# GNN message layer on one core: W4 moved behind the segment sum to the epilogue, with the PSUM banks of z1, z3 and the sums assigned anew

### What does this kernel compute?

```python
def _L0_gnn_ref(x, edge_index, edge_attr, W1, b1, W2, b2, W3, b3, W4, b4):
    x_j = x[edge_index[0]]
    x_i = x[edge_index[1]]
    msg = jnp.concatenate([x_i, x_j - x_i], axis=-1)      # 64
    h = jax.nn.relu(msg @ W1 + b1)                        # 64
    h = jax.nn.relu(h @ W2 + b2)                          # 128
    h = jax.nn.relu(h @ W3 + b3)                          # 64
    m = h @ W4 + b4                                       # 32
    s = jax.ops.segment_sum(m, i_idx, num_segments=N_NODES)
    cnt = jax.ops.segment_sum(jnp.ones((m.shape[0],), m.dtype), i_idx, num_segments=N_NODES)
    return s / jnp.maximum(cnt, 1.0)[:, None]
...
h = jnp.maximum(_layernorm(x, axis=-1), 0.0)
x = x + _L0_gnn_ref(h, edge_index, ...)
```

### What was edited?

W4 is linear, so it commutes with the sum over edges. The matmul with W4, ScalarE's copy of seg into SBUF that fed it, and their two semaphores are taken out of the loop. VectorE adds seg (65 rows: 64 features and the count) from PSUM to acc, which now has 65 rows instead of 33; the epilogue's transposes become matmuls with W4. seg alternates between two banks of its own (1 and 5); z1 and z3 keep one bank each instead of two; bank 6 no longer holds y beside low_ps, so the waits on acc_done before the low_ps matmuls are gone, and the seg matmuls wait for the addition of two groups earlier. The pipeline is one step shorter for TensorE and ScalarE.

```diff
-        acc = big[0:DX, :]
+        acc = big[0:HX, :]
...
-                z1 = [bank[b][:, 0:HE] for b in range(2)]
+                z1 = bank[0][:, 0:HE]
                 z2 = banks[:, 2:4, 0:HE]
-                z3 = bank[4:6]
-                seg = [z3[b][0:HX, T * H3:T * H3 + W] for b in range(2)]
+                z3 = bank[4][:, 0:T * H3]
+                seg = [bank[b][0:HX, 0:W] for b in (1, 5)]
                 low_ps = bank[6][:, 0:3 * H1]
-                y = bank[6][0:DX, 256:256 + W]
...
@@ TensorE, step g @@
-                            unless_zero(pe, h3_ready, g - 3)
-                            nc.tensor.matmul(z3[b][:, 0:T * H3], ones_b[:], b_k[:].unsqueeze(1).to_broadcast([3, T, H3]), start=True, stop=False)
+                            unless_zero(pe, h3_ready, g - 2)
+                            nc.tensor.matmul(z3, ones_b[:], b_k[:].unsqueeze(1).to_broadcast([3, T, H3]), start=True, stop=False)
...
                             pe.wait_ge(h3_ready, g - 2)
+                            unless_zero(pe, acc_done, g - 4)
                             for j in range(T):
                                 last = nc.tensor.matmul(seg[b], h3[:, b, j, :], O[:, s, j, :],
...
-                        if live(g - 4):
-                            pe.wait_ge(segc_ready, g - 3)
-                            unless_zero(pe, acc_done, g - 4)
-                            unless_zero(pe, low_sum, lows(n))
-                            unless_zero(pe, back_cp, rounds_copied(g - 1))
-                            nc.tensor.matmul(y, w4[:], seg_sb[:], start=True, stop=True).then_inc(y_ready, 1)
                         if live(g):
-                            unless_zero(pe, h1_ready, g - 1)
+                            unless_zero(pe, h1_ready, g)
...
                             pe.wait_ge(back_cp, rounds_copied(g))
-                            pe.wait_ge(acc_done, g - 3)
                             for k in range(LB):
                                 last = nc.tensor.matmul(low_ps, S_oh[:, (v + 1) % 2, k, :], ...
...
@@ ScalarE, step g @@
-                        if live(g - 3):
-                            act.wait_ge(seg_ready, g - 2)
-                            unless_zero(act, y_ready, g - 3)
-                            nc.scalar.activation(seg_sb[:], seg[(u - 3) % 2], ACT.Copy).then_inc(segc_ready, 1)
...
@@ VectorE, step g @@
-                            dve.wait_ge(y_ready, g - 3)
+                            dve.wait_ge(seg_ready, g - 3)
...
-                            nc.vector.tensor_tensor(acc[:, bass.ds(first, W)], y, acc[:, bass.ds(first, W)],
+                            nc.vector.tensor_tensor(acc[:, bass.ds(first, W)], seg[u % 2], acc[:, bass.ds(first, W)],
                                                     ALU.add).then_inc(acc_done, 1)
...
@@ epilogue, TensorE @@
-                        last = nc.tensor.transpose(bank[b][0:NP, c * DX:(c + 1) * DX], part[:, b, c, :], ident[0:DX, 0:DX])
+                        last = nc.tensor.matmul(bank[b][0:NP, c * DX:(c + 1) * DX], part[:, b, c, :], w4[:], start=True, stop=True)
```

More of the change, by code:

```diff
@@ L332, in zero @@
                     sp.dma_start(acc[:, c:c + ZC].rearrange("p (a b) -> p a b", b=500),
-                                 zeros[0:DX, :].unsqueeze(1).to_broadcast([DX, ZC // 500, 500])).then_inc(acc_zero, 16)
+                                 zeros[:].unsqueeze(1).to_broadcast([HX, ZC // 500, 500])).then_inc(acc_zero, 16)
                 sp.wait_ge(rel_b, 1)
@@ L617, in build @@
                 h3 = fsb("h3", [P, 2, T, HX])
-                seg_sb = fsb("seg_sb", [HX, W])
                 word = fsb("word", [QP, S], i32)
@@ L648, in build @@
                 z1_ready, z2_ready, z3_ready, seg_ready = fsem("z1_ready"), fsem("z2_ready"), fsem("z3_ready"), fsem("seg_ready")
-                segc_ready, y_ready, turn_sp, turn_v = fsem("segc_ready"), fsem("y_mm"), fsem("turn_sp"), fsem("turn_v")
+                turn_sp, turn_v = fsem("turn_sp"), fsem("turn_v")
                 h1_ready, h2_ready, h3_ready, acc_done = fsem("h1_ready"), fsem("h2_ready"), fsem("h3_ready"), fsem("acc_done")
@@ L753, in step @@
                             pe.wait_ge(h2_ready, g - 1)
-                            unless_zero(pe, h3_ready, g - 3)
-                            nc.tensor.matmul(z3[b][:, 0:T * H3], ones_b[:], b_k[:].unsqueeze(1).to_broadcast([3, T, H3]), start=True, stop=False)
+                            unless_zero(pe, h3_ready, g - 2)
+                            nc.tensor.matmul(z3, ones_b[:], b_k[:].unsqueeze(1).to_broadcast([3, T, H3]), start=True, stop=False)
                             for j in range(T):
-                                last = nc.tensor.matmul(z3[b][:, j * H3:(j + 1) * H3], h2[:, b, j * P:(j + 1) * P], w3[:],
+                                last = nc.tensor.matmul(z3[:, j * H3:(j + 1) * H3], h2[:, b, j * P:(j + 1) * P], w3[:],
                                                         start=False, stop=(j == T - 1))
@@ L775, in step @@
                             last.then_inc(z2_ready, 1)
-                        if live(g - 4):
-                            pe.wait_ge(segc_ready, g - 3)
-                            unless_zero(pe, acc_done, g - 4)
-                            unless_zero(pe, low_sum, lows(n))
-                            unless_zero(pe, back_cp, rounds_copied(g - 1))
-                            nc.tensor.matmul(y, w4[:], seg_sb[:], start=True, stop=True).then_inc(y_ready, 1)
                         if live(g):
-                            b = u % 2
                             pe.wait_ge(ot_ready, n + 1)
                             pe.wait_ge(a_in[v], (n - v) * (16 // UV) + 16)
-                            unless_zero(pe, h1_ready, g - 1)
+                            unless_zero(pe, h1_ready, g)
                             for f in range(2):
-                                nc.tensor.matmul(z1[b][f * H1:(f + 1) * H1, :], A_w[:, v, :], OT[:, v % 2, h * GE + f * HE:h * GE + (f + 1) * HE],
+                                nc.tensor.matmul(z1[f * H1:(f + 1) * H1, :], A_w[:, v, :], OT[:, v % 2, h * GE + f * HE:h * GE + (f + 1) * HE],
                                                  start=True, stop=False, tile_position=(0, f * H1))
@@ L794, in step @@
                                 f, j = k % 2, k // 2
-                                last = nc.tensor.matmul(z1[b][f * H1:(f + 1) * H1, j * P:(j + 1) * P],
+                                last = nc.tensor.matmul(z1[f * H1:(f + 1) * H1, j * P:(j + 1) * P],
                                                         B_g[:, u, f * 2 + j, :], ident[:],
@@ L803, in step @@
                             unless_zero(pe, low_sum, lows(n))
-                            unless_zero(pe, acc_done, g - 3)
                             for k, j in enumerate(range(*ROUNDS[i])):
@@ L819, in step @@
                             last.then_inc(low_mm, 1)
-                    groups(pe, step, after=4)
+                    groups(pe, step, after=3)
                 @fblock.scalar
@@ L831, in step @@
                             unless_zero(act, seg_ready, g - 3)
-                            nc.scalar.activation(h3[:, b, :, 0:H3], z3[b][:, 0:T * H3].rearrange("p (j d) -> p j d", j=T),
+                            nc.scalar.activation(h3[:, b, :, 0:H3], z3.rearrange("p (j d) -> p j d", j=T),
                                                  ACT.Relu).then_inc(h3_ready, 1)
-                        if live(g - 3):
-                            act.wait_ge(seg_ready, g - 2)
-                            unless_zero(act, y_ready, g - 3)
-                            nc.scalar.activation(seg_sb[:], seg[(u - 3) % 2], ACT.Copy).then_inc(segc_ready, 1)
                         if live(g - 1):
@@ L846, in step @@
                             unless_zero(act, z2_ready, g - 1)
-                            nc.scalar.activation(h1[:, b, :], z1[b], ACT.Relu, bias=b1c[:]).then_inc(h1_ready, 1)
+                            nc.scalar.activation(h1[:, b, :], z1, ACT.Relu, bias=b1c[:]).then_inc(h1_ready, 1)
                             if live(g + U):
@@ L880, in step @@
                                                      ACT.Copy).then_inc(back_cp, 1)
-                    groups(act, step, after=3)
+                    groups(act, step, after=2)
                 @fblock.vector
@@ L1048, in build @@
                 s_one = gsb("s_one", [NP, HX])
-                s_oneT = gsb("s_oneT", [HX, NP])
-                one_T, one_y = gsem("one_T"), gsem("one_y")
                 g_turn, pad_ready = gsem("g_turn"), gsem("pad_ready")
@@ L1119, in _ @@
                         nc.tensor.transpose(bank[4][0:HX, 0:NP], s_one[:], ident[0:NP, 0:NP]).then_inc(one_tr, 1)
-                        pe.wait_ge(one_T, c + 1)
-                        nc.tensor.matmul(bank[5][0:DX, 0:NP], w4[:], s_oneT[:], start=True, stop=True).then_inc(one_y, 1)
                 @gblock.scalar
@@ L1176, in _ @@
                         dve.wait_ge(one_tr, c + 1)
```

(6 more changed lines are left out.)

### What does the profiler show before the change?

The page is one execution under the profiler, slowest core; times in us unless marked ns, Lnnn a source line. Parts: engine busy times, 40 slices in busy tenths (PEclk is TensorE's granted clock), DMA queues, the critical chain, the costliest instruction groups (busy, mean ns, idle before and its releaser), DMA issues. The chain is left out here.

```text
span 4073.9 us, 103952 instructions
## 1 busy us (share of the span) xinstructions
PE 3436.9 (84%) x34025; PEld 2728.6 (67%) x34025; DVE 2232.7 (55%) x3210; ACT 1384.9 (34%) x4098; POOL 2813.0 (69%) x2882
## 2 busy tenths in 40 slices
PE   3798888878888878888888888888888888888887
PEld 2576666666666667667767676676777767777676
DVE  6635555565555554555555555555555555555553
ACT  2233223322232223333333333333333333333334
POOL 6777766665565566777777777777777777777760
PEclk9869877887788888999999999999999999999998
DMA  6222211111121112222222222222222222222220
GB/s 169 55 47 45 42 40 36 40 36 35 37 41 36 35 36 41 47 46 46 46 46 46 46 45 46 46 46 46 45 46 46 46 46 46 46 46 46 46 45 22
DMA packets 329505, 188.43 MB, mean 46 GB/s; under 512 B 174158, under 2 KB 280183, under 8 KB 329067
## 3 DMA queue, kind: packets, MB, share of 16 engines
q0 software_dynamic: 91104, 93.41, 12.4%
q1 hardware_dynamic: 237329, 92.08, 9.9%
q10 hardware_dynamic: 884, 0.50, 0.0%
HBM read 172.29 MB, written 11.77 MB: 45 GB/s over the span
## 5 line engine op out<-in xcount | busy, mean ns | idle before, releaser
L164 POOL DMA_INDIRECT B_g<-B_tab,idx x2845 | 2790.6, 981 | 1136.2 <-issue 840.9
L991 DVE TENSOR_TENSOR big<-bank,big 33x42 f32 x806 | 156.5, 194 | 1531.1 <-PE bank L781 1055.4
L817 PE MATMUL bank<-B_l,S_oh 128*128 128x192 bf16 x6822 | 681.8, 259 | 352.6 <-DVE big L991 345.0
L1009 DVE TENSOR_TENSOR S_oh<-low_r,bank 128x2304 bf16<-128x2304 int16 x379 | 964.2, 2544 | 0.3
L757 PE MATMUL bank<-w,h 128*128 128x64 f32 x6448 | 950.8, 294 | 0.0
L757 PEld LDWEIGHTS bank<-w,h 128*128 128x128 f32 x6448 | 836.6, 203 | 103.6 <-issue 15.1
L817 PEld LDWEIGHTS bank<-B_l,S_oh 128*128 128x128 bf16 x6822 | 594.5, 103 | 444.8 <-DVE S_oh L1009 272.7
L832 ACT ACTIVATE h<-bank 128x256 f32<-128x256 f32 x806 | 309.7, 384 | 1684.6 <-PE bank L757 1680.2
L773 PE MATMUL bank<-h,w 64*128 64x256 f32 x3224 | 604.3, 453 | 0.6 <-ACT h L847 0.6
L795 PE MATMUL bank<-ident,B_g 128*64 128x128 f32 x6448 | 578.9, 285 | 0.0
L842 ACT ACTIVATE h<-bank,b2c 128x512 f32<-128x512 f32 x806 | 543.5, 674 | 3.8 <-PE bank L773 3.0
(11 more groups left out here) (134 smaller groups left out, 1490.8 us busy)
## 6 DMA issues: line engine op xcount, KB each, us to landing
rel_r<-rel_tab SPq DMA_DIRECT2D x806, 64.0 KB
B_g<-B_tab,idx POOLq DMA_INDIRECT x2845
low_r<-low_tab SPq DMA_DIRECT2D x379, 32.0 KB
A_w<-A_tab SPq DMA_DIRECT2D x403, 15.8 KB
A_tab<-A_p SPq DMA_DIRECT2D x2, 1008.0 KB
big<-zeros SPq DMA_DIRECT2D x5, 322.3 KB
out_dram<-o_sb SPq DMA_DIRECT2D x10, 156.2 KB
big<-in_src SPq DMA_DIRECT2D x4, 384.0 KB
```

The costliest lines, as they stand in the source:

```text
L164: nc.gpsimd.indirect_dma_start(out=B_g[:, u, j, :], out_offset=None, in_=B_tab[:, :], in_offset=bass.IndirectOffsetOnAxis(ap=idx[:, u, j:j ...
L817: last = nc.tensor.matmul(low_ps, S_oh[:, (v + 1) % 2, k, :], B_l[:, k, :, :].rearrange("p k d -> p (k d)"), start=(k == 0), stop=(k == LB ...
L1009: nc.vector.tensor_tensor(S_oh[:, w % 2, :, :], low_r[:, w % RR, :].unsqueeze(1).to_broadcast([P, LB, LC]), blk_p.unsqueeze(2).to_broadcas ...
```

### How fast was the old version?

| | |
|---|---|
| time, median of 3 | 4072.76 us (4056.13 to 4074.39) |
| the profiled execution: own time, span | 4075.61 us, 4073.9 us |
| TensorE matmul busy | 3436.9 us (84%) |
| TensorE weight load busy (overlaps matmul) | 2728.6 us (67%) |
| GpSimd busy | 2813.0 us (69%) |
| VectorE busy | 2232.7 us (55%) |
| ScalarE busy | 1384.9 us (34%) |
| mean granted TensorE clock | 0.929 of full speed |

### What happened to the run time?

Faster: a run takes 6.9% less time than it did.

The changed kernel took 3781.54 us (median of 4, 3770.61 to 3789.17) against 4064.45 us for the kernel before (median of 4); the ratio is 0.931 (95% interval 0.926 to 0.936). The profiled execution had a span of 3773.7 us against 4073.9 us.

What follows compares the result with a forecast made beforehand. TensorE's in-order chain set the pace, with GpSimd's gathers close behind as the cap after the change. 4073 - 41 (unsorted part) - 129 (sorting groups) + 3 (epilogue) = 3906 us, 8 times in 10 between 3845 and 3990 us.

Steps and rivals of the forecast that it cites:

- the gathers would cap the late part: Where nothing is sorted, gathers at 1.253 us against a pace of 1.274 us allow only 1.6%, about 41 us.
- TensorE alone could run a unit in about 7.7 us: Late in the loop, without W4 matmuls, the 0.68 us wait and ScalarE's copy, TensorE's 8.9 us unit takes about 7.7.
- two thirds of 193 us of GpSimd's waits for indices: In groups with sorting, 129 us of GpSimd's 193.2 us of waits comes back; VectorE's one-hot matrix and sorting stay in order.
- The prediction's own rate: In groups with sorting, a gather takes 1.008 + 0.30 = 1.31 us against a pace of 1.60 us.
- 41 + 129 = 170: Forecast savings: 41 us where nothing is sorted, from 1500 us on, and 129 us in the groups with sorting.
- 3 us forecast: In the epilogue, the matmuls moved there may cost 3 us.
- the prediction's way to a slower kernel: TensorE's pauses with single z1/z3 banks and mid-step gather waits lower its clock: 3% on 2540 us, about 4085 us; slower 0.03.
- shorter stalls: In groups with sorting, low_ps no longer waits for the addition, so shorter stalls should lift the granted clock of 0.84.

### Why was the prediction right in its direction and too small in its size?

**The main cause of the outcome.** In the kernel before, TensorE's in-order chain was slower than GpSimd's gathers: GpSimd waited 282 us beyond its own gaps of 0.30 us, and was ahead by the full buffer of 16 groups of gathered rows at the end, which left 61 us more of work after the last gather than the changed kernel has. The change made TensorE's chain faster than the gathers in every stage, so the gathers now set the pace from the first to the last. It did so by two separate things, each of which was also tried alone. One is that what VectorE adds no longer shares a PSUM bank with low_ps (the 18 matmuls at the end of each unit). That cuts a ring of waits in which low_ps waited for an addition that stood behind y (the product with W4), a 2.54 us one-hot matrix and a sorting piece. With y put in a bank of its own and these waits taken out, and W4 left in the loop, the kernel took 3739 us, 0.919 of the time before. (The changed kernel also has its sums ready for VectorE a step earlier; with the wait ahead of low_ps alone put back into it, it took 3780 us, no more than without.) The other is the work of W4: moved to the epilogue, with the ring of waits kept whole by added waits, it gave 3888 us, 0.957. The two do not add (330 us and 179 us alone, 283 us together). With the first alone GpSimd already waits for nothing but its own gaps (873.7 us of idle time), so the second has nothing left to win and costs 17 us in the epilogue.

**That the gathers would cap the late part: right.** The prediction put the gathers at 1.253 us against a pace of 1.274 us and took 1.6%, 41 us. After the change it is 1000/795 = 1.258 us late in the loop; the saving there is 1.3%.

**That TensorE alone could run a unit in about 7.7 us: right.** Where rows were waiting for it, one unit without a sorting piece in the timeline after goes from this z3 (L753) to that of the next unit in 7.81 us, with no matmul waiting for VectorE:

```profile
841.44 0.30 PE L753 MATMUL bank<-b_k,ones_b 3*128 3x256 bf16 x1
...
847.65 1.66 PE L807 MATMUL bank<-B_l,S_oh 128*128 128x192 bf16 x18
...
849.25 0.28 PE L753 MATMUL bank<-b_k,ones_b 3*128 3x256 bf16 x1
```

**That two thirds of 193 us of GpSimd's waits for indices would come back in the sorting stage, 129 us: the step that failed most.** The window it was read from ended at 1350 us, while VectorE's sorting went on to 1541 us. All such waits of the kernel came to 290 us, 244 of them from 500 to 1600 us, in the waits of the kernel before:

```profile
POOL B_g L164 <- ACT idx L156: 244.1, 92, 8.5
```

In the waits of the kernel after, from 120 to 1350 us, the row that stood at 193.2 us is

```profile
POOL B_g L164 <- ACT idx L156: 11.6, 38, 0.3
```

38 times the ordinary gap of 0.3 us. Nothing called for the discount to two thirds: VectorE's one-hot matrix and piece still stand in its order, but TensorE's low_ps no longer waits for them, and the buffer of 16 groups smooths what is left. The prediction's own rate held the answer. At 1.31 us a gather, 752 gathers need 984 us of that window's 1200, which is 216 us to be won there and not 129. The 931 gathers that the kernel before starts by 1500 us are started by 1298 us after the change, 202 us earlier. From first to last gather it is 256.5 us, where 41 + 129 = 170 was forecast.

**The work after the last gather: a term that the prediction left out of its sum.** A producer that waits for its consumer has filled its buffer, and the consumer must empty it alone at the end. The trace before showed it: the last gather started at 3963.8 us, and the loop ended at 4040.6 us. When the gathers became the limit this went from 76 to 15 us, 61 us of the gain.

**The epilogue: 3 us forecast, 17 us measured.** The matmuls with W4 are twice as many instructions as the transposes that they replaced, each as long. Groups of the epilogue, the kernel before and then the kernel after:

```profile
L1220 PE MATMUL bank<-ident,part 33*125 33x33 f32 x100 | 22.5, 394 | 7.0 <-ACT part L1209 6.9
```

```profile
L1201 PE MATMUL bank<-w,part 65*125 65x33 f32 x200 | 42.2, 398 | 4.8 <-ACT part L1190 4.8
```

Before, ScalarE's copies (23.7 us) and TensorE (22.5 us) took turns; now TensorE's 42.2 us are most of the epilogue's 51. The granted clock there is 0.50 (the 1.2 GHz level) in both kernels.

**That pauses for gathered rows might cost TensorE its clock, the prediction's way to a slower kernel: it did not happen on the whole.** TensorE pauses for gathered rows at most 1.5 us at a time from 1700 to 3700 us, and the granted clock from 2500 to 3500 us is 0.99. In the sorting stage it rose from 0.84 to 0.95, as the prediction expected from shorter stalls. Single places do show the cost. Before, 18 matmuls took 1.65 us after a wait of 0.67 us and 2.38 us after one of 4.13 us; in the kernel after, behind a wait for gathered rows, they took 3.06 us:

```profile
837.72 0.80 PE L787 MATMUL bank<-ident,B_g 128*64 128x128 f32 x8 [1.56 <-DMA B_g<-B_tab,idx]
...
838.45 3.06 PE L807 MATMUL bank<-B_l,S_oh 128*128 128x192 bf16 x18
```

That the clock follows how busy the engine has been is what the Trainium skill says in "TensorE: Matmul & The Clock Gate", under "What's actually happening", and these rows agree. One row stands apart: in the epilogue after the change TensorE is busy 28.0 us of the 33 from 3740 us on, at a granted clock of 0.50, and no run here tries why.

**What stays open.** The kernel with y in its own bank and W4 kept in the loop is 43 us faster than the changed kernel by the medians, 32 us by the profiled executions. The profiles put 17 us on the epilogue and 19 us on the gathers' own time (2780.1 against 2798.8 us in all, 977 against 984 ns each); why a gather is 7 ns longer was not tried.

### What carries over to other kernels?

Where two limits lie within a few per cent, compute the gain by stage as the present pace against the next limit's own cost per item, and add what changes at the ends: the limit that takes over also decides how full the buffer between the two is when the source runs dry. A wait of 4 us in the trace of the consumer is worth only what is left after the buffer has evened it out, and after the consumer has caught up in later stages. The same standstill before low_ps cost 273 us with W4's work in the loop (4012 against 3739 us) and 42 us without it (3824 against 3782 us). Part of the difference lies in the sorting stage itself (11.3 against 10.1 us a unit while the standstill was there). Part is whether the consumer has any margin over the producer later: at 8.67 us a unit, against 8.78 for its seven gathers, it emptied a buffer of 16 groups; at 8.93 us it kept the buffer full to the end. Before work is moved to free an engine, look at whether its result shares a buffer with something else or is asked for in the step that makes it; here a bank of its own for y gave 330 us, and moving the matmul 179 us.

### What did the runs show of the hardware?

A gather that GpSimd starts while VectorE's COPY_PREDICATED runs, whose mask and data are both in SBUF, does not end until 0.77 to 0.82 us after the copy has ended. In the kernel before this holds for all 62 gathers that start during one of the 72 copies; they take 0.95 to 1.83 us instead of 0.94, by how much of the copy was still to come. The 70 gathers that had started before a copy and were overtaken by it took 0.95 us on average. Two copies and the gathers beside them, in the timeline of the kernel before:

```profile
893.90 0.94 POOL L164 DMA_INDIRECT B_g<-B_tab,idx  x1 [0.30 <-issue]
894.13 1.28 DVE L914 COPY_PREDICATED p_h<-c_b,p_h 101x1008 int32<-101x1008 int32 x1
...
895.14 1.06 POOL L164 DMA_INDIRECT B_g<-B_tab,idx  x1 [0.30 <-issue]
...
911.04 1.26 DVE L914 COPY_PREDICATED p_h<-c_b,p_h 101x992 int32<-101x992 int32 x1
911.36 1.72 POOL L164 DMA_INDIRECT B_g<-B_tab,idx  x1 [0.30 <-issue]
```

The first copy ends at 895.41 us and its gather at 896.20 us; the second ends at 912.30 us and its gather at 913.08 us.

That GpSimd shares its SBUF interfaces with VectorE and contends with VectorE's instructions of two SBUF inputs is stated in the Trainium skill, "GPSIMD Engine Reference", "Specifications". These rows agree, though no run took the copies alone away. Without any of the shift passes the mean gather fell from 981 to 966 ns, 43 us over 2845 of them. The 62 gathers took 21 us more than 0.94 us each; the rest of the 43 is not traced to a cause, and that kernel gathered other rows as well. Such delays matter more after the change than before, since every 10 ns of a gather is now 28 us of the kernel.
